# Softmax reciprocals written repeated over their head's columns by one instruction, in both attentions

### What does this kernel compute?

```python
# self attention, 16 heads of 16 columns; bias from Pluecker lines of token pairs
logits = q @ k.T * DH ** -0.5 + abs(bias_raw) * bias_scale      # per batch and head, causal mask
out = softmax(logits, -1) @ v
x = layernorm(x + out @ Wout.T + bout)
# cross attention, 16 heads of 64 columns, 256 keys of a context of width 192
scores = q @ k.T * 64 ** -0.5
x = layernorm(x + softmax(scores, -1) @ v @ w_out + b_out)
# mixture of 32 experts, 4 for each token, capacity 256, and a shared expert
x = layernorm(x + routed(x) + shared(x))
```

### What does the change do?

In both attentions the small reciprocal and the copy that repeats it become one reciprocal, whose input is the sums read repeated and whose output is the repeated block. The semaphore step between the two instructions goes, and so do the small tiles `ri` and `ri2`; the numbers of steps in a pass are lowered to fit.

```diff
-S_STEPS, X_STEPS, N_STEPS = 4, 21, 7
+S_STEPS, X_STEPS, N_STEPS = 3, 17, 7
...
-        rs, ri = sb("rs", [P, TT, H]), sb("ri", [P, TT, H])
+        rs = sb("rs", [P, TT, H])
...
-        rs2, ri2 = sb("rs2", [P, TT, XH]), sb("ri2", [P, TT, XH])
+        rs2 = sb("rs2", [P, TT, XH])
...
                 def sums():
                     dve.wait_ge(probs_ready, u.s16 + H)
                     nc.vector.memset(scratch[:, 16:17], 0.0)
-                    s_next(nc.vector.reciprocal(ri[:, :, :], rs[:, :, :]))
-                    nc.vector.tensor_copy(rib[:, :, :].rearrange("p j (h d) -> p (j h) d", d=DH),
-                                          ri[:, :, :].rearrange("p j h -> p (j h)").unsqueeze(2).to_broadcast(
-                                              [P, TT * H, DH])).then_inc(sums_ready, 1)
+                    nc.vector.reciprocal(rib[:, :, :].rearrange("p j (h d) -> p (j h) d", d=DH),
+                                         rs[:, :, :].rearrange("p j h -> p (j h)").unsqueeze(2).to_broadcast(
+                                             [P, TT * H, DH])).then_inc(sums_ready, 1)
...
                 def sums2(g):
                     hs = slice(4 * g, 4 * g + 4)
                     dve.wait_ge(a_done, u.a + (u.an["s", 4 * g + 3] + 1 + RA))
-                    x_next(nc.vector.reciprocal(ri2[:, :, hs], rs2[:, :, hs]))
-                    nc.vector.tensor_copy(rib2[:, :, :].rearrange("p j (h d) -> p j h d", d=XD),
-                                          ri2[:, :, hs].unsqueeze(3).to_broadcast([P, TT, 4, XD])
-                                          ).then_inc(sums2_ready, 1)
+                    nc.vector.reciprocal(rib2[:, :, :].rearrange("p j (h d) -> p j h d", d=XD),
+                                         rs2[:, :, hs].unsqueeze(3).to_broadcast([P, TT, 4, XD])
+                                         ).then_inc(sums2_ready, 1)
```

### What does the profiler show before the change?

One profiled execution on the slowest core, in us unless ns is written; L12 is line 12 of the kernel. 1 busy time (PEld: TensorE's weight loads), 2 busy tenths in 40 slices (PEclk: granted clock), 3 DMA queues, 4 the chain that ended last, 5 costly groups with the idle time before them and its releaser, 6 DMA issues.

```text
span 1040.1 us, 18514 instructions
## 1 busy us (share of the span) xinstructions
PE 898.2 (86%) x6447; PEld 642.1 (62%) x6447; DVE 660.7 (64%) x2131; ACT 446.7 (43%) x1477; POOL 308.4 (30%) x298
## 2 busy tenths in 40 slices
PE   3798999999999999999999999999989977999600
PEld 2656676667567666766676667666656666788500
DVE  5565877587758766776776687758463744233277
ACT  0373565356445734662566256535643511223200
POOL 1440004330441226040504240432005014577701
PEclk9989999999999999999999999999899989999855
DMA  9960000100020001000100110010001044789273
GB/s 271 402 263 21 16 2 1 56 22 2 1 77 1 2 22 56 2 2 21 57 2 1 38 40 2 2 51 17 1 1 41 1 133 113 249 285 297 100 291 113
DMA packets 51384, 79.93 MB, mean 77 GB/s; under 512 B 7696, under 2 KB 40016, under 8 KB 51296
## 3 DMA queue, kind: packets, MB, share of 16 engines
q1 hardware_dynamic: 40800, 53.55, 16.0%
q0 software_dynamic: 8192, 16.82, 4.5%
q10 hardware_dynamic: 2304, 8.39, 2.2%
HBM read 43.05 MB, written 35.72 MB: 76 GB/s over the span
## 4 chain that ended last, share of the span: by engine, by line
PE 65%; DVE 13%; POOL 7%; issue 6%; DMA 4%; SPq 2%; ACT 2%; ACTq 0%; POOLq 0%; DVEq 0%
PE bank L700 7%; PE bank L755 6%; PE bank L686 6%; PE bank L744 5%; POOL by_token L1119 5%; PE bank L585 5%; PE bank L652 5%; PE bank L663 4%; PE bank L715 4%; PE bank L603 4%; PE bank L618 4%; PE bank L539 3%; PE bank L569 2%; DVE nm L1352 2%; DMA by_token<-kt,hp 2%
## 5 line engine op out<-in xcount | busy, mean ns | idle before, releaser
L959 ACT ACTIVATE prpt<-bank,nm 128x256 f32<-128x256 f32 x256 | 117.7, 472 | 106.0 <-DVE nm L1352 106.0
L950 ACT ACTIVATE prpt<-abnl,nm 128x128 f32<-128x128 f32 (+1 forms) x256 | 113.3, 444 | 21.6 <-DVE nm L1297 21.6
L1352 DVE TENSOR_REDUCE nm<-bank 128x2 f32<-128x512 f32 x128 | 82.2, 684 | 56.7 <-PE bank L700 56.7
L1078 POOL TENSOR_TENSOR rv<-va,powers 128x2 f32<-128x2 f32 x8 | 5.8, 721 | 330.9 <-DVE va L1328 330.9
L1066 POOL TENSOR_TENSOR rn<-ss,powers 128x64 f32<-128x64 f32 x8 | 84.4, 10544 | 46.8 <-DVE ss L1257 46.8
L1297 DVE CUSTOM_DVE_ANT_0 abnl<-abnl,bank,nsgn 128x128 f32<-128x128 f32 (+1 forms) x256 | 91.6, 411 | 0.9 <-issue 0.7
L1508 DVE COPY prpt<-bank 128x512 f32<-128x512 f32 x128 | 81.8, 680 | 0.0
L970 ACT ACTIVATE abnl<-bank 128x384 f32<-128x384 f32 x128 | 55.8, 488 | 57.7 <-PE bank L589 56.8
L700 PE MATMUL bank<-kt,abnl 64*128 64x256 f32 x512 | 72.6, 401 | 2.3 <-issue 1.9
L715 PE MATMUL bank<-cst,prpt 128*128 128x128 f32 x512 | 71.7, 280 | 0.9
L715 PEld LDWEIGHTS bank<-cst,prpt 128*128 128x128 f32 x512 | 54.7, 141 | 24.5 <-ACT prpt L959 16.5
(11 more groups left out here) (204 smaller groups left out, 1831.9 us busy)
## 6 DMA issues: line engine op xcount, KB each, us to landing
slots<-zero SPq DMA_DIRECT2D x16, 512.0 KB, 6.4
by_token<-zero SPq DMA_DIRECT2D x16, 512.0 KB, 6.5
prpt<-wgu SPq DMA_DIRECT2D x32, 256.0 KB, 3.1
stage<-wdn SPq DMA_DIRECT2D x32, 128.0 KB, 3.5
abnl<-slots SPq DMA_DIRECT2D x16, 256.0 KB, 3.6
wall_s<-slots SPq DMA_DIRECT2D x16, 256.0 KB, 4.5
prpt<-by_token ACTq DMA_DIRECT2D x8, 512.0 KB, 5.3
ct<-ctxT SPq DMA_DIRECT2D x16, 192.0 KB
```

The source lines that it names most:

```text
L950: ins = nc.scalar.activation(pr[:, h % RING, cols], nl[:, h % RING, cols], ACT.Exp, bias=nm[:, h % RING, j:j + 1], scale=-1.0, accum_out=r ...
L959: ins = nc.scalar.activation(pr[:, h % RING, j * T:(j + 1) * T], o[:, j * T:(j + 1) * T], ACT.Exp, bias=nm2[:, h % RING, j:j + 1], scale=1 ...
L1352: nc.vector.tensor_reduce(nm2[:, h % RING, :], bank[u.a_bank("s", h)][:, :].rearrange("p (j t) -> p j t", j=TT), X, ALU.max, negate=True). ...
```

### What were the times without the change?

| | before |
|---|---|
| median of 3 runs | 1039.63 us (1039.47 to 1039.64) |
| the profiled execution's own time | 1042.0 us |
| its span in the trace | 1040.1 us |
| TensorE matmul busy | 898.2 us (86%) |
| VectorE busy | 660.7 us (64%) |
| ScalarE busy | 446.7 us (43%) |
| GpSimd busy | 308.4 us (30%) |
| mean granted TensorE clock | 0.957 of full speed |
| chain that ended last | TensorE 65%, VectorE 13%, GpSimd 7%, issue 6%, DMA 4% |

### What was expected?

The prediction took TensorE, working in a fixed order, to bound the two attentions. Delays of 85 us (cross) and 21 us (self), 106 us less 3 us for slack, led to 1142 us, with 1120 to 1162 as the range.

### Did it help?

Slower: a run takes 13.8% more time than it did.

The changed kernel takes 1183.63 us (median of 4 runs, 1180.92 to 1186.80). Beside the kernel before on the same chip the ratio is 1.1382, with a 95% interval of 1.1351 to 1.1413: about 144 us slower.

What follows compares the result with a forecast made beforehand.

Steps and rivals of the forecast that it cites:

- The price of a column: VectorE's reciprocals in both attentions: 6.5 ns for each column, carried on from small reciprocals to about 3.45 us for 512 columns.
- The strongest way to the other side: Both attentions: a wide reciprocal of a repeated operand runs at the copy's 0.43 us; kernel near 1035 us; chance of faster 0.05.
- Where it lands: Row maxima and TensorE's transposes delayed about 2.66 us in 32 cross attention places, 85 us; self attention 8 x 2.67 = 21 us.
- 3 us taken off for slack: Some groups of the attentions have small slack, so 3 us of the 106 us of delays were taken off.
- TensorE is too full to win a stall back, so nearly all of the 106 us should reach the end: TensorE in both attentions: the delays of 85 us and 21 us pass almost whole into the kernel's time.

### Why the prediction held in its direction and missed in its size

**The main cause.** Each column of a reciprocal costs VectorE about 6.2 ns, so one instruction that writes 512 of them takes 3.34 us where a small reciprocal and a copy took 0.62 to 0.77 us, 40 times over. TensorE waits for it each time, and behind most of these waits it runs for a while at the lower of its two clock levels, 1.2 in place of 2.4 GHz. The kernel went from 1039.64 to 1183.63 us. About 103 of the 144 us are the longer hold of VectorE and about 41 us are the clock: with useless matmuls keeping TensorE busy in the same waits, and the reciprocals unchanged, the kernel took 1143.05 us. The added matmuls delay the transposes by some 4 us in all, so the clock's part is at least 41 us and the hold's at most 103 us.

**The price of a column: right.** The prediction read 6.5 ns a column from small reciprocals and estimated 3.45 us for 512 columns; the trace shows 3.34 us. The strongest way to the other side was that this slope holds for small instructions alone and a wide reciprocal of a repeated operand runs as fast as a copy. It did not come true, and the operand has no part in the price: the reciprocal of 512 dense columns took 3.35 us as well. The Trainium skill (VectorE: DVE Perf Modes, section "First, the fixed hardware budget") says that the reciprocal is an iterated division in the pipeline; the trace agrees in so far as one column costs 6.2 ns where the copy of 512 columns, 427 ns, costs less than 1 ns for each. The same section of the Trainium skill gives a repeat count of 8; if each repeat took one cycle of the 0.96 GHz that this page of the Trainium skill has for VectorE, that would be an estimated 8.3 ns a column. The measured 6.2 ns decides.

**Where it lands: right.** The prediction said that the transposes and the row maxima of the next heads stand right behind the reciprocal, and that TensorE would wait each time. It waits in all 40 places, for 102.9 us in total, which is 94.6 us more than before. The prediction came to 103 us for the stalls, after 3 us taken off for slack, and with the clock kept up the kernel did lose 103 us, some 4 us of it by the added matmuls. That the two figures agree to the microsecond is in part luck. Two errors cancel in it. The prediction let the cross attention's reciprocal and copy fill 0.79 us, from a group whose copy took 0.65 us; in 26 of the 32 groups the next instruction of VectorE began 0.57 us after the reciprocal, in all of them 0.62 us on average. It put the wide reciprocal at 3.45 us, and the next instruction began 3.26 us after it. So VectorE was held 2.64 us longer, and the prediction had 2.66 us.

**The step that failed: "TensorE is too full to win a stall back, so nearly all of the 106 us should reach the end".** The prediction's sum ended there: it put the time of the matmuls behind a stall at no change, without a reason. It priced the stall and took for granted that the matmuls behind it would run as they did before. They did not: after a stall of some 2.3 us the trace shows a granted clock of 0.59 over the next 4.2 us, and the eight value matmuls of that place take 1.98 us where they take 1.08 us in the kernel without the stall. Over the run the value matmuls of the cross attention rose from 390 to 488 ns, and TensorE's busy time by 50.7 us for the same matmuls. That left-out term is what lies between 1142 and 1183.63 us: the kernel that kept TensorE busy in the stalls took 1143.05 us. The kernel before gave two hints. In its trace TensorE is busy for 23.60 of 24.12 us of a cross attention, at a granted clock of 1.00, so that a change which adds 40 gaps, of 2.6 us on average, had the clock to lose. And in its last cross attention it issues five matmuls, in a function called `keep_warm`, whose result the next scores overwrite.

The Trainium skill (TensorE: Matmul & The Clock Gate, section "HAM oscillation — how this bites in real kernels") tells of a kernel in which a wait in each step of a loop drops the matmul clock again each time. The trace agrees with the pattern in most places: a stall, slow matmuls, then full clock, with granted clocks of 1.00, 0.59 and 1.00 in the three stretches of one such place. The same section of the Trainium skill counts the loss as half of the time spent at the lower clock. The trace agrees here too: with levels of 1.2 and 2.4 GHz, mean clocks of 0.957 and 0.919 are 89 and 191 us at the lower level, and half of the 102 us between them is 51 us, beside the 50.7 us by which TensorE's busy time grew. With the useless matmuls in the waits the mean of 0.961 is 89 us again.

Not every stall did so. Of the 40, 28 have some time at the lower clock in the 4.2 us from the start of their transposes, and 12 have none; what sets the 12 apart stays open. One of the 12 is in the same batch; after a wait of 2.18 us its transposes and value matmuls run as in the kernel before:

```profile
580.96 0.66 PE L727 MATMUL bank<-cst,y 128*128 128x128 f32 x4 [2.18 <-DVE y L1357]
...
581.55 1.08 PE L744 MATMUL bank<-prpt,v 128*64 128x256 f32 x8
```

**That it is the hold and not the reciprocal** is shown by the kernel before with six further copies in each place: VectorE was held 2.8 us longer each time with no wide reciprocal at all, and the kernel took 1196.31 us at a mean clock of 0.91.

What stays open is how the 41 us divide between the two attentions. With the self attention alone changed the kernel took 1065.93 us, 22 to 31 us over the kernel before, for stalls that grew by 20 us; the share of the clock in that is hardly above the scatter of the runs, though in the slowest of them two matmul groups behind the stalls went from 419 to 522 ns and from 379 to 429 ns.

### What carries over to other kernels?

Divide before you repeat: the reciprocal was paid by the column written, 6.2 ns each, so the small reciprocal and the cheap copy were the better pair although they are two instructions with a handover. And when a change adds stalls to an engine that is nearly full at its higher clock, add the slower work behind each stall to the length of the stall: here it was 41 us on top of 103. Whether that term is in a loss can be tested at once by giving TensorE useless matmuls in the wait.

### What did the runs show of the hardware that was not expected?

- Useless work made a kernel faster: three matmuls in each of 40 waits, 110.7 us of TensorE's time, none of it needed, brought the changed kernel from 1183.63 to 1143.05 us. The kernel before does the same with five matmuls in its last cross attention.
- A stall that grows by 0.45 us (the copy of the sums put ahead of the reciprocal) cost about 0.8 us each: (1215.77 - 1183.63) / 40, from one run of the longer kernel, since TensorE's busy time grew as well, by 13.4 us.
- The wide reciprocal has the same price for a repeated and for a dense operand, 3341 and 3353 ns.
